# Item features as one run of rows per partition, pieces of consecutive items, and x queued ahead of the second piece

## What was changed

Items are numbered anew within `h_rows`. Before, partition group g held a run of 2496 items, and a piece took 416 of each of the four runs. Now a piece is 1664 consecutive items, 416 for each group. Its features are loaded by one DMA as 104 partitions of 16 rows each (8 KB in one run), in place of 24 DMAs of 512 B rows in all. TensorE turns four of the 16 rows at a time (104 columns each, 24 groups in place of 20), and ScalarE puts the columns in the order of items as it copies them out of PSUM, in two strided copies per group; the product for a piece follows when all of its four groups are copied. The split of `h` into high parts goes piece by piece, and the first pieces' adjacency loads on ScalarE's queue are issued earlier. In SyncE's queue, x and the remainder columns of the first chunk come ahead of the second piece of the adjacency, two of whose four ranges move to ScalarE's queue.

```diff
-    FEAT_PARTS = [(0, 8), (8, 24), (24, 40), (40, 56), (56, 68), (68, KT)]
-    FIRST_TURN = 9
+    FR = 16
+    FP = NG * J // FR
+    FIRST_TURN = 11
...
+        featT = adjT[:, 1, 0:7, :].rearrange("p k u -> p (k u)")[:, 0:2 * KP * P].rearrange("p (s m) -> p s m", s=2)
+        feat_raw = [h_rows[0:FP, n * FR:(n + 1) * FR, :] for n in range(4)]
+        feat_raw.append(placed("feat_4", [P, FR, D], adj_high_at, F32)[0:FP, :, :])
+        feat_raw.append(placed("feat_5", [P, FR, D], adj_high_at - FR * D * 4, F32)[0:FP, :, :])
...
+        feat_groups = [(n, r) for n in range(PIECES) for r in range(0, FR, 4)]
+        item_groups = [(n, t, min(4, KP - t)) for n in range(PIECES) for t in range(0, KP, 4)]
+        QP = FR // 4
...
# load_adj (and load_first in the same way)
-                                  rows[a * BLK:b * BLK, g * GI + i * J:g * GI + (i + 1) * J]
+                                  rows[a * BLK:b * BLK, (i * NG + g) * J:(i * NG + g + 1) * J]
...
+        def load_features(eng, pieces):
+
+            for n in pieces:
+                eng.dma_start(feat_raw[n].rearrange("p r f -> p (r f)"),
+                              item_feat[n * NG * J:(n + 1) * NG * J, :].rearrange("(p r) f -> p (r f)", r=FR)
+                              ).then_inc(feat_loaded[n], 16)
...
# SyncE
-            load_features(sp, range(NG), (0,))
+            load_features(sp, range(0, 3))
...
-            load_features(sp, range(NG), range(1, len(FEAT_PARTS)))
+            load_features(sp, range(3, PIECES))
...
+                    if starting and i == 1:
+                        bring_x(k)
                     if k.there and not (starting and i == 0):
-                        load_adj(sp, k, i, range(NG) if starting and i == 1 else (0, 1))
...
+                        load_adj(sp, k, i, (0, 1))
+                    if i == 1 and k.there and not starting:
+                        bring_x(k)
...
# ScalarE
+            def high_rows(i):
+
+                act.wait_ge(h_ready, QP * (i + 1) + (i == PIECES - 1))
+                act.activation(h_high[:, i, :, :], h_rows[:, i * KP + WHOLE:(i + 1) * KP, :], ACT.Copy
+                               ).then_inc(h_high_ready, 1)
+
+            load_first(act, first_parts[0:4])
...
+            for q, (n, r) in enumerate(feat_groups):
+                load_first(act, first_parts[q + 4:q + 5])
+                if q == 6:
+                    load_adj(act, At(0, 0, 0), 1, (2, 3))
 
                 act.wait_ge(feat_turned, q + 1)
-                after(act, h_psum, q - 1)
-                w = P * len(item_groups[q]) - (P - BLK) * (q == NQ - 1)
-                act.activation(featT[:, q % 2, 0:w], bank[4 + q % 2][:, 0:w], ACT.Copy).then_inc(featT_ready, 1)
+                after(act, h_psum, (n - 1) * QP)
+                to = featT[:, n % 2, :].rearrange("p (k g b r) -> p r g k b", g=NG, b=2, r=FR)[:, r:r + 4, :, :, :]
+                of = bank[4 + q % 2][:, :].rearrange("p (r m) -> p r m", r=4)[:, :, 0:FP].rearrange(
+                    "p r (g k b) -> p r g k b", g=NG, b=2)
+                for b in range(2):
+                    ins = act.activation(to[:, :, :, :, b], of[:, :, :, :, b], ACT.Copy)
...
+                if r == 0 and n in (2, 3):
+                    high_rows(n - 2)
...
# TensorE
+            def turn_items(q):
+
+                n, r = feat_groups[q]
+                if r == 0:
+                    pe.wait_ge(feat_loaded[n], 16 * (1 + (n == PIECES - 1)))
+                after(pe, featT_ready, q - 1)
+                for rr in range(4):
+                    ins = pe.transpose(bank[4 + q % 2][:, rr * P:rr * P + FP], feat_raw[n][:, r + rr, :], ident[0:FP, 0:FP])
+                ins.then_inc(feat_turned, 1)
...
+            def item_rows(q):
+
+                n, t, w = item_groups[q]
+                pe.wait_ge(featT_ready, QP * (n + 1))
+                after(pe, h_ready, q - 1)
+                for m in range(w):
+                    ins = pe.matmul(bank[6 + q % 2][:, m * P:(m + 1) * P], featT[:, n % 2, (t + m) * P:(t + m + 1) * P],
+                                    wiT[:], start=True, stop=True)
...
+                ins.then_inc(h_psum, 1)
+
+            for q in range(NQ + QP):
...
+                if q < NQ:
+                    turn_items(q)
+                if q >= QP:
+                    item_rows(q - QP)
```

More of the change, by code:

```diff
@@ L178, in graph_moe_kernel @@
         parT = sb("parT", [P, P])
-        wi_nat, wu_nat, par = (adjT[:, 1, 2, n * P:(n + 1) * P] for n in range(3))
-        featT = adjT[:, 1, 0:2, :]
+        wi_nat, wu_nat, par = (adjT[:, 1, 7, n * P:(n + 1) * P] for n in range(3))
+        featT_odd = adjT[:, 1, 7, 3 * P:3 * P + BLK]
+        featT = adjT[:, 1, 0:7, :].rearrange("p k u -> p (k u)")[:, 0:2 * KP * P].rearrange("p (s m) -> p s m", s=2)
+        adj_high_at = high_at + SPLIT * PIECES * D * 4
+        feat_raw = [h_rows[0:FP, n * FR:(n + 1) * FR, :] for n in range(4)]
+        feat_raw.append(placed("feat_4", [P, FR, D], adj_high_at, F32)[0:FP, :, :])
+        feat_raw.append(placed("feat_5", [P, FR, D], adj_high_at - FR * D * 4, F32)[0:FP, :, :])
+        assert FR * D <= SPLIT * U and PIECES == 6 and adj_high_at - FR * D * 4 >= high_at + 2 * SPLIT * D * 4
         flat = nat[:, :, :, :].rearrange("p s r j -> p (s r j)")
@@ L227, in graph_moe_kernel @@
         consts_loaded = sem("consts_loaded")
-        feat_loaded = [sem(f"feat_loaded{n}") for n in range(len(FEAT_PARTS))]
+        feat_loaded = [sem(f"feat_loaded{n}") for n in range(PIECES)]
         first_loaded = sem("first_loaded")
@@ L243, in graph_moe_kernel @@
         h_psum = sem("h_psum")
+        odd_turned = sem("odd_turned")
         h_ready = sem("h_ready")
@@ L316, in graph_moe_kernel @@
         b1_psum = sem("b1_psum")
-        item_groups = [list(range(4 * q, min(4 * q + 4, KT))) for q in range(-(-KT // 4))]
-        item_groups[-1].append(KT)
+        feat_groups = [(n, r) for n in range(PIECES) for r in range(0, FR, 4)]
+        item_groups = [(n, t, min(4, KP - t)) for n in range(PIECES) for t in range(0, KP, 4)]
         NQ = len(item_groups)
+        QP = FR // 4
+        assert NQ == len(feat_groups) and KP % 4 == 1 and FP * FR == NG * J and BLK == 2 * FR
         class At:
@@ L401, in load_first @@
                 eng.dma_start(nat[g * BLK:(g + 1) * BLK, s, :, :],
-                              rows[s * HR * BLK:(s + 1) * HR * BLK, g * GI:g * GI + J]
+                              rows[s * HR * BLK:(s + 1) * HR * BLK, g * J:(g + 1) * J]
                               .rearrange("(r a) j -> a r j", a=BLK)).then_inc(nat_loaded[s], 16)
[L405 to L413, removed]
+        def load_features(eng, pieces):
[3 more added lines that the diff above has]
+                              ).then_inc(feat_loaded[n], 16)
+            if PIECES - 1 in pieces:
                 eng.dma_start(h_rows[0:BLK, KT, :], item_feat[REM0:N, :]).then_inc(feat_loaded[-1], 16)
@@ L470, in _, with bring_x @@
                 sp.dma_start(dst, src).then_inc(consts_loaded, 16)
-            load_features(sp, range(NG), range(1, len(FEAT_PARTS)))
+            load_features(sp, range(3, PIECES))
+            def bring_x(k):
+                after(sp, x1_ready, k.c - 1)
+                xr = k.rows(x)
+                move_rows(sp, k, lambda t, t0, m: xin[0:m, k.s, t, :], lambda t, t0, m: xr[t0:t0 + m, :],
+                          (xin[:, k.s, :, :], xr.rearrange("(t p) d -> p t d", p=P) if not k.last else None),
+                          x_loaded[k.s], 16)
+                after(sp, rem_turned, k.c)
+                sp.dma_start(rem_nat[:, 0:k.n // BLK, :],
+                             k.rows(adj)[:, REM0:N].rearrange("(r a) j -> a r j", a=BLK)
+                             ).then_inc(rem_loaded, 16)
             def step(k):
@@ L557, in _ @@
             first_parts = [(s, g) for s in range(2) for g in range(NG)]
-            load_first(act, first_parts[0:3])
+            def high_rows(i):
[3 more added lines that the diff above has]
+            load_first(act, first_parts[0:4])
             act.wait_ge(wT_psum, 2)
@@ L561, in _ @@
             act.activation(wuT[:], ps_x[:, D:2 * D], ACT.Copy).then_inc(wT_ready, 1)
-            for q in range(NQ):
-                if q % 2 == 1 and q < 10:
-                    load_first(act, first_parts[3 + q // 2:4 + q // 2])
+            for q, (n, r) in enumerate(feat_groups):
+                load_first(act, first_parts[q + 4:q + 5])
+                if q == 6:
+                    load_adj(act, At(0, 0, 0), 1, (2, 3))
                 act.wait_ge(feat_turned, q + 1)
-                after(act, h_psum, q - 1)
-                w = P * len(item_groups[q]) - (P - BLK) * (q == NQ - 1)
-                act.activation(featT[:, q % 2, 0:w], bank[4 + q % 2][:, 0:w], ACT.Copy).then_inc(featT_ready, 1)
-            act.wait_ge(par_turned, 1)
[L571 to L575, removed]
+                after(act, h_psum, (n - 1) * QP)
[4 more added lines that the diff above has]
```

(38 more changed lines are left out.)

## What the kernel has to compute

```python
def reference(x, adj, item_feat, W_item, b_item, W_user, b_user, ...):   # x 10000 x 128, adj 10000 x 10000, all fp32
    h = item_feat @ W_item.T + b_item                 # 10000 x 128
    b = layernorm(x) @ W_user.T + b_user
    x = x + relu(adj @ h + b)
    x = x + moe(layernorm(x), Wr, br, ln_g, ln_b, W1, b1, W2, b2)   # 8 experts, top 2, gelu between two matmuls
    return x
```

## Where the time went without the edit

| what | before |
|---|---|
| time, median of 3 runs | 1794.07 us (1792.56 to 1797.21) |
| profiled execution, its own time | 1791.84 us |
| its span | 1790.1 us |
| TensorE busy | 1668.9 us (93% of the span) |
| VectorE busy | 1525.4 us (85%) |
| GpSimd busy | 1233.3 us (69%) |
| ScalarE busy | 598.5 us (33%) |
| moved by DMA | 479.90 MB, mean 268 GB/s |

### One profiled run, no edit

How to read it: one execution, slowest core, us unless ns; L and a number is a source line. 1 busy time by engine, 2 the same in 40 slices (tenths; PEclk the granted TensorE clock), 3 DMA queues, 4 the chain that set the end, 5 groups by cost and what they waited for, 6 DMA issues and landing times.

```text
span 1790.1 us, 23828 instructions
## 1 busy us (share of the span) xinstructions
PE 1668.9 (93%) x6278; PEld 1059.1 (59%) x6278; DVE 1525.4 (85%) x2512; ACT 598.5 (33%) x549; POOL 1233.3 (69%) x1115
## 2 busy tenths in 40 slices
PE   5899999999999999999999999999997599999960
PEld 5555555555555555555555555555565478888850
DVE  2778898998998998998998998998988678888855
ACT  2322222222222222222222222222222288888850
POOL 0476568678678678678778768768777447787870
PEclk9999999999999999999999999999998599999995
DMA  9999999999999999999999999999976732222218
GB/s 211 298 316 325 324 314 318 325 316 326 327 304 335 318 322 329 330 310 330 328 317 325 328 317 324 332 315 316 337 224 198 181 89 83 81 83 80 83 58 349
DMA packets 346818, 479.90 MB, mean 268 GB/s; under 512 B 34233, under 2 KB 337937, under 8 KB 346001
## 3 DMA queue, kind: packets, MB, share of 16 engines
q1 hardware_dynamic: 204816, 250.33, 47.6%
q10 hardware_dynamic: 130880, 206.22, 35.1%
q0 software_dynamic: 11072, 22.76, 3.8%
HBM read 443.84 MB, written 35.37 MB: 268 GB/s over the span
## 4 chain that ended last, share of the span: by engine, by line
PE 63%; DVE 15%; issue 7%; POOL 7%; DMA 4%; SPq 3%; DVEq 0%; ACT 0%; POOLq 0%; ACTq 0%
PE bank L824 31%; DVE adjT L994 8%; PE bank L928 6%; PE bank L916 6%; PE bank L837 5%; PE bank L832 5%; PE bank L834 5%; POOL y_slots L776 2%; DVE xn L982 2%; POOL adj_rest L705 2%; PE bank L419 2%; SPq L410 2%; DMA y_far<-y_slots 2%; POOL expert_regions L714 2%; PE bank L425 1%
## 5 line engine op out<-in xcount | busy, mean ns | idle before, releaser
L994 DVE STREAM_TRANSPOSE adjT<-nat 128x3328 f32<-128x3328 f32 x238 | 834.3, 3544 | 87.4 <-PE bank L837 87.4
L705 POOL TENSOR_TENSOR adj_rest<-adjT,adj_high 128x512 fp32r<-128x512 f32 (+1 forms) x600 | 733.2, 1254 | 212.1 <-ACT adj_high L599 212.1
L824 PE MATMUL bank<-adjT,h_rows 128*128 128x512 f32 (+1 forms) x1920 | 832.2, 586 | 3.5 <-DVE h_rows L965 3.0
L824 PEld LDWEIGHTS bank<-adjT,h_rows 128*128 128x128 f32 x1920 | 359.5, 190 | 417.2 <-issue 402.6
L599 ACT ACTIVATE adj_high<-adjT 128x2560 fp32r<-128x2560 f32 (+1 forms) x120 | 274.9, 2291 | 799.9 <-PE bank L837 799.7
L776 POOL DMA_INDIRECT y_slots<-spare,place_now x188 | 236.0, 1255 | 100.8 <-issue 60.7
L832 PE MATMUL bank<-adj_high,h_high 128*128 128x512 f32 (+1 forms) x600 | 278.3, 464 | 0.0
L837 PE MATMUL bank<-adj_rest,h_high 128*128 128x512 f32 (+1 forms) x600 | 235.1, 392 | 4.8 <-POOL adj_rest L705 3.4
L834 PE MATMUL bank<-adj_high,h_rest 128*128 128x512 f32 (+1 forms) x600 | 231.4, 386 | 0.0
L714 POOL DMA_INDIRECT expert_regions<-rows,dest x158 | 159.0, 1006 | 41.3 <-issue 40.7
L832 PEld LDWEIGHTS bank<-adj_high,h_high 128*128 128x128 f32 x600 | 112.9, 188 | 46.6 <-issue 27.7
(11 more groups left out here) (151 smaller groups left out, 1470.2 us busy)
## 6 DMA issues: line engine op xcount, KB each, us to landing
nat<-in_adj ACTq DMA_DIRECT2D x468, 416.0 KB, 7.8
nat<-in_adj SPq DMA_DIRECT2D x468, 416.0 KB, 7.6
spare<-expert_regions SPq DMA_DIRECT2D x47, 260.0 KB, 2.9
y_near<-y_slots SPq DMA_DIRECT2D x3, 1792.0 KB, 10.4
xin<-in_x SPq DMA_DIRECT2D x19, 256.0 KB, 9.0
x_kept<-x SPq DMA_DIRECT2D x19, 256.0 KB, 10.0
h_rows<-in_L_gnn_item_feat SPq DMA_DIRECT2D x12, 256.0 KB, 8.7
y_slots<-spare,place_now POOLq DMA_INDIRECT x188
```

The lines of the kernel that those rows point to most:

```text
L705: pool.tensor_tensor(adj_rest[:, i % TS, WHOLE + j, 0:k.n], adjT[:, i % TS, WHOLE + j, 0:k.n], adj_high[:, j, 0:k.n].bitcast(F32), ALU.sub ...
L824: pe.matmul(acc[k.s][:, 0:k.n], h_rows[:, i * KP + j, :], adjT[:, i % TS, j, 0:k.n], start=(i == 0 and j == 0), stop=False)
L994: dve.transpose(adjT[:, i % TS, :, a * BLK:b * BLK].rearrange("p k (r a) -> p r k a", a=BLK), nat[:, s, 0:b - a, :].rearrange("p r (k j) - ...
```

## On the chip

Run time stayed within half a per cent, up by 0.33%.

The changed kernel took 1802.18 us in the median (1800.18 to 1805.07, 7 runs) against 1794.76 us of the kernel before in the same series. The ratio on record is 1.0033, with a 95% interval of 1.0019 to 1.0047; the two medians alone give 1.0041. The changed kernel is slower by a little, and clear of the measurement's uncertainty. The profiled execution's span is 1798.5 us, 8.4 us over the 1790.1 us of before.

What follows compares the result with a forecast made beforehand. The prediction took the start's feature loads as the bound, with TensorE setting the pace from about 75 us on. First adjacency matmul 13 us earlier plus 4 us from x ahead made 17 us less: 1777 us, range 1768 to 1788.

Steps and rivals of the forecast that it cites:

- Short feature rows as the reason for the slow start: Start loads: 512 B feature rows hold the DMA to 224 GB/s; 8 KB packets would reach the later 319 GB/s.
- Last features at 34 us: Start: some 10.3 MB needed by 40 us take 32 us at 319 GB/s, so the last features land near 34 us.
- Nine us of work from the last features to the first adjacency matmul: Start: eight groups' turning and multiplying remain, about 9 us; first adjacency matmul at 43 us, 13 us earlier.
- x ahead of the second piece, 4 us: Start: with x queued first, the 18.5 us from first adjacency matmul to the second piece's lose 4 us more.
- No effect in the chunks: From about 75 us on: TensorE stays busy, only the adjacency columns read move, packets keep their size; no saving or loss.
- The strongest way to the other side, ScalarE setting the pace by slow copies: Start: copies at 0.9 us each, 24 pairs 43 us, first adjacency matmul near 60 us, 1798 us; slower overall: chance 0.06.
- my 0.34: ScalarE in the start: one strided copy of 208 columns costs about 0.34 us; 24 pairs 16 us, hidden behind loads.

## Afterwards

### Why the prediction was wrong

The main cause: the features as 8 KB runs did not make the start's loads faster, and the adjacency loads that ScalarE issues earlier ran into the slow path and stopped the engine. Up to the last feature packet the changed kernel moved 9.5 MB in 48.7 us, 194 GB/s; the kernel before moved 8.8 MB in about 41.7 us, 210 GB/s. ScalarE stood in three issues from 26.66 to 39.81 us, and TensorE, waiting for its copies, went on at 40.86 us with 16 of its 24 groups of feature rows still to be turned. The kernel before had its last wait for features at 36.12 us, with ten of 20 groups left. So the first adjacency matmul came 13.0 us later, at 69.28 us: 4.7 us for the later end of the wait and 8.3 us for the longer work behind it. With ScalarE's issue ten groups later the pause was gone, but only 3.8 us came back, because the engines then waited for the loads themselves (VectorE until 50.45 us for the first piece). That leaves 9.2 us to the slow loads and the work behind them. x ahead of the second piece gave 5.1 us back; 13.0 less 5.1 are 7.9 us, near the 8.4 us by which the spans differ.

**Short feature rows as the reason for the slow start: this step failed.** The forecast read 224 GB/s in the start against 319 in the chunks, put it down to 512 B rows, and gave the 8 KB runs 319 GB/s. They got 194 GB/s up to the last feature packet, and three more rows speak against it. In the trace of the kernel before, from 48 to 56 us, only adjacency packets of 1664 B move, the same kind that runs at 319 GB/s in the chunks, and they reach 218 GB/s (windows; the last column is GB/s):

```profile
48.00:56.00 8.00, 5.33 (x45) 4.73 (x43) 7.77 (x14) 3.61 (x8) 0.00 (x0) 0.96 1.09 218
```

That row stood in the trace of the kernel before. And with all start loads on one queue, the 8 KB features alone went at 181 GB/s, slower than the 206 GB/s of the 512 B rows between 10 and 16 us in the kernel before. Part of that is the number of partitions: the DMA share was 0.82, and at a full share it would be 221 GB/s, an estimate, still far from 319. Runs of 2 KB did no better than before: 11.0 MB in 53.3 us are 206 GB/s. What holds the features' rate in the start stays open.

**Last features at 34 us: mis-sized by the same step; about 48.7 us measured.** 10.3 MB at 319 GB/s gave it; the start's own rate of about 200 GB/s would have given 52 us, later than the kernel before had its features. The part of the change that moves half of the second piece's loads ahead then only adds bytes to a full path.

**Nine us of work from the last features to the first adjacency matmul: this step failed too; 20.6 us measured.** It took the last features for the last thing waited for. But TensorE came to the last piece's features only at 57.24 us, 8.5 us after they had landed, and took 12.0 us from there, over the 9 forecast. What it had waited for was ScalarE. I priced what ScalarE copies and put what it issues at nothing: three issues of adjacency loads held it from 26.66 to 39.81 us. That its queue was full is inferred from the issue times. Behind the hold came 28.4 us of work without a wait for a load; from 45 to 60 us TensorE was busy for 13.9 of 15 us. With these loads issued ten groups later the hold was gone, and the first matmul came 3.8 us earlier (65.50 us) at 1797.9 us, against 1794.29 us of the kernel before. So taking the hold away gives back the smaller part of the loss.

**x ahead of the second piece, 4 us: right.** The stretch from the first adjacency matmul to the second piece's fell from 18.5 to 13.4 us. With that part alone the kernel before went from 1794.29 to 1787.01 us (ratio 0.9954, 0.9939 to 0.9969), though its profiled start shows only 3.4 us of that; the features' new way costs more than x ahead gives.

**No effect in the chunks: right, as far as the profiles show.** What follows the second piece's first matmul took 1715.9 us against 1715.4 us.

**The strongest way to the other side, ScalarE setting the pace by slow copies: not what happened.** A copy took 0.55 us in the mean, over my 0.34 but under the 0.9 that the rival needed, and from 10 to 70 us ScalarE stood 19.5 us for TensorE and 12.7 us in issues.

### What to carry to other kernels

Before blaming a packet size for a low rate, find a stretch in the trace where other packets move alone: if these are as slow, the size isn't it. In a start that waits for its loads, put what is waited for first (x here: 0.46%); moving more loads to the front did not help here, and loading less ahead of the first use was not tried. An engine that computes on the path should not issue loads into a queue that is behind: its next instruction waits for the issue, 13.15 us here. And the time at which the last load lands is not yet the path: look which engine waits for it, and how much work stands behind the last wait.

### What the runs showed of the hardware

Which partitions two queues write at the same time decides their rate for the adjacency loads. With partitions 0 to 63 on one queue and 64 to 127 on the other, the kernel before ran at 351 GB/s from 600 to 640 us; with both queues on the same half, at 218 GB/s, and the kernel took 2230.68 us (one run) in place of some 1794. The Trainium skill's page SBUF — State Buffer, section "Door 1: The DMA port swizzle", has each half of the partitions on its own half of the ports; the two rates agree with that. But 8 KB feature loads on both halves (partitions 0 to 63 from one queue, 64 to 103 from the other) stayed at 211 GB/s, so another limit holds them, and it stays open here. One queue that loads one range of 32 partitions at a time had the same 218 GB/s (the kernel before, 48 to 56 us). Its 512 B feature rows went one such range at a time too, at 206 GB/s from 10 to 16 us; that this is why its start was slow is likely, but no run here shows it.

A load on 104 partitions kept 0.82 of the 16 DMA engines busy and moved 181 GB/s. The Trainium skill's page DMA: Bandwidth & Descriptors, section "Why a DMA increments its semaphore by 16 and not by 1", says that a load uses the largest number of engines up to 16 that divides its slowest dimension on both sides. For 104 partitions that makes 13 of 16, an estimate of 0.81, and the row agrees.

Two busy queues got turns of about a packet each: from 34 to 44 us, with ScalarE's issue later, 241 packets on the features' queue (1.72 MB) and 234 on the adjacency's (0.36 MB) went through; with 2 KB runs for the features it was 736 (1.20 MB) and 667 (1.04 MB). The counts are not always that near: in the changed kernel from 30 to 40 us they were 217 and 314. So a queue of short packets beside one of long packets gets the smaller part of the bytes.
